# One strip of sorted rows through a pair of experts at once

## The diff under test

A strip now begins at the offset of a pair of experts and goes through both: the gates of the pair form one product with 128 output rows (64 per expert), the downs one product over 128 rows. ScalarE applies silu in PSUM to a group at once; VectorE then multiplies each strip by a mask in one operation: in the upper 64 rows a column counts if it lies below the first expert's count, in the lower 64 rows if it lies at or above it (a negated column number against a negated bound). There are 80 regular strips (20 groups) and still 64 overflow strips (16 groups), in another interleaving. Overflow weights come one pair at a time, all issued by SyncE, into a ring of two groups. The bounds of the overflow strips are stored to memory and loaded back to all rows. TensorE issues the first product two groups ahead. VectorE does one of the four chained copies of a group, ScalarE three; 16 instead of 8 of the weighings of the routed rows' coefficients are done ahead of the stage.

```diff
+NP = NE // 2
-FULL = NE // BLK
-EXTRA = 64
+FULL = NP // BLK
+EXTRA = SLOTS // P
-XIN, WSR, WOG = 10, 4, 4
+XIN, WSR, WOG = 10, 4, 2
+ZR, GR, YR = 3, 2, 3
+EARLY_WEIGHTS = 16
 for full in range(FULL):
     STEPS.append((full, None))
-    if full % 5 in (1, 4):
-        STEPS.append((None, full // 5 * 2 + full % 5 // 3))
+    if full % 5:
+        STEPS.append((None, full // 5 * 4 + full % 5 - 1))
...
# SyncE (the downs that GpSimd issued before are gone from GpSimd)
+            def load_extra_weights(o):
                 if o >= WOG:
                     sp.wait_ge(yg_done, AT_OVER[o - WOG] + 1)
...
                 for b in range(BLK):
-                    home = w_extra((2 * o + b // 2) % (2 * WOG))
-                    sp.dma_start(home[:, b % 2 * INTER:(b % 2 + 1) * INTER], gate_rows[bass.ds(at[b], P, 12), :]
-                                 ).then_inc(wov_gate[o % WOG], 16)
+                    for n in range(2):
+                        sp.dma_start(w_extra(o, b)[:, n * P:(n + 1) * P],
+                                     pair_rows[bass.ds(at[b] + n * WG, P, 2 * WG), :]
+                                     ).then_inc(wov_loaded[o % WOG], 16)
...
+            sp.dma_start(bound_dram.rearrange("a n -> n a"), tab_out[:, 2:3]).then_inc(bound_stored, 16)
...
+            sp.wait_ge(bound_stored, 16)
+            sp.dma_start(bound[:, NP:NP + EXTRA], bound_dram.to_broadcast((P, EXTRA))).then_inc(bound_loaded, 16)
...
# ScalarE
+            def block_silu(m):
+                act.wait_ge(zg_done, m + 1)
+                act.activation(ps[:, B_Z + m % ZR, :], ps[:, B_Z + m % ZR, :], ACT.Silu).then_inc(sg_done, 1)
...
-                for b in range(2, BLK):
+                act.wait_ge(yg_done, m + 1)
+                for b in range(1, BLK):
                     act.wait_ge(placed, m * BLK + b)
...
+            for m in range(XGROUPS):
+                if m + 2 < XGROUPS:
+                    block_silu(m + 2)
+                keep_y(m)
# VectorE
+            def block_gate(m):
+                dve.wait_ge(sg_done, m + 1)
+                if m >= GR:
+                    dve.wait_ge(yg_done, m - GR + 1)
+                full, over = STEPS[m]
+                first = full * BLK if over is None else NP + over * BLK
+                for b in range(BLK):
+                    cols = slice(b * P, (b + 1) * P)
+                    last = dve.scalar_tensor_tensor(
+                        out=g_blk[:, m % GR, cols], in0=column[:, :], scalar=bound[:, first + b:first + b + 1],
+                        in1=ps[:, B_Z + m % ZR, cols], op0=ALU.is_lt, op1=ALU.mult)
+                last.then_inc(g_done, 1)
...
+            block_gate(0)
+            for m in range(XGROUPS):
+                if m + 1 < XGROUPS:
+                    block_gate(m + 1)
+                keep_y(m)
+                for n in range(weighed, min(weighed + 1 + m % 2, ST * TOPK)):
+                    weigh(n)
+                    weighed = n + 1
# TensorE
+            def block_inner(m):
...
+                if m >= ZR:
+                    pe.wait_ge(g_done, m - ZR + 1)
...
+                if over is not None:
+                    pe.wait_ge(wov_loaded[over % WOG], 32 * BLK * (over // WOG + 1))
...
+            def block_down(m):
+                pe.wait_ge(g_done, m + 1)
+                if m >= YR:
+                    pe.wait_ge(placed, BLK * (m - YR + 1))
...
             block_inner(0)
             block_inner(1)
+            for m in range(XGROUPS):
+                if m + 2 < XGROUPS:
+                    block_inner(m + 2)
+                block_down(m)
```

More of the change, by code:

```diff
@@ L231, in w_full, with w_extra, of_pair @@
             return xn[:, 0:DT, :].rearrange("p t h -> p (t h)")[:, 0:2 * WG * P]
-        def w_extra(n):
+        def w_extra(over, b):
+            n = over % WOG * BLK + b
             home, at = (wmod_sb, n) if n < 3 else (proj_sb, n - 3) if n < 5 else (h2T, n - 5)
             return home[:, at * 2 * P:(at + 1) * 2 * P]
+        def of_pair(home, side):
+            return home.rearrange("p (e a) -> p a e", a=2)[:, side, :]
         def by_block(home, n):
@@ L249, in adaln_layer @@
         y_rows = nc.dram_tensor("expert_rows", (SLOTS, H), F32, kind="Internal").ap()
-        gate_rows = experts.rearrange("g p (c k) -> (g p c) k", k=INTER)
-        down_rows = experts.rearrange("g p (c k) -> (g p c) k", k=H)
+        bound_dram = nc.dram_tensor("bound_scratch", (1, EXTRA), F32, kind="Internal").ap()
+        pair_rows = experts.rearrange("g p (c k) -> (g p c) k", k=P)
         ps = ctx.enter_context(nc.psum_tensor("ps", [P, 8, BANK], F32))
@@ L284, in adaln_layer @@
         ws_loaded = [sem(f"ws_loaded{s}") for s in range(WSR)]
-        wov_gate = [sem(f"wov_gate{s}") for s in range(WOG)]
-        wov_down = [sem(f"wov_down{s}") for s in range(WOG)]
+        wov_loaded = [sem(f"wov_loaded{s}") for s in range(WOG)]
+        bound_stored = sem("bound_stored")
+        bound_loaded = sem("bound_loaded")
         y_stored = sem("y_stored")
@@ L354, in adaln_layer @@
         yt_kept_d = sem("yt_kept_d")
+        column_set = sem("column_set")
+        bound_ready = sem("bound_ready")
+        zsh_done = sem("zsh_done")
+        gsh_done = sem("gsh_done")
+        ysh_done = sem("ysh_done")
+        yg_kept = sem("yg_kept")
         zg_done = sem("zg_done")
+        sg_done = sem("sg_done")
         g_done = sem("g_done")
         yg_done = sem("yg_done")
-        yg_kept = sem("yg_kept")
         placed = sem("placed")
@@ L398, in first_columns, with full_pair, full_of @@
             return tab_i[0:1, 0, over * BLK + first:over * BLK + end]
-        def full_expert(m, b):
-            return divmod(SHARED + m * BLK + b, 2)
+        def full_pair(full, b):
+            return 1 + full * BLK + b
+        def full_of(group):
+            return (WG * group + WG - 2) // BLK
         def x_dram(a, g):
@@ L509, in _ @@
             group, over = WSR, 1
-            for n, (full, _) in enumerate(STEPS):
-                if over < EXTRA_GROUPS and (over < WOG or AT_OVER[over - WOG] <= SH_GROUPS + n - 1):
-                    load_extra_gates(over)
+            for n in range(XGROUPS):
+                while over < EXTRA_GROUPS and (over < WOG or AT_OVER[over - WOG] <= n):
+                    load_extra_weights(over)
                     over += 1
-                if group < WGROUPS and AT_FULL[(WG * 2 * (group - WSR + 1) - 1 - SHARED) // BLK] <= SH_GROUPS + n:
+                while group < WGROUPS and AT_FULL[full_of(group - WSR)] <= n:
                     load_full_weights(group)
@@ L672, in _ @@
             pool.memset(x_sorted[:, SLOTS:COLS], 0.0).then_inc(pad_set, 1)
[L674 to L690, removed]
             got = 0
@@ L844, in keep_x, with shared_silu, keep_y @@
                                bias=mod[:, M_COL[SB]:M_COL[SB] + 1], scale=cb_p1[:, :]).then_inc(xt_kept_a, 1)
[L846 to L858, removed]
+            def shared_silu(n):
+                act.wait_ge(zsh_done, n + 1)
+                act.activation(g_blk[0:INTER, n, :], ps[0:INTER, B_SH + n, :], ACT.Silu).then_inc(gsh_done, 1)
+            def block_silu(m):
+                act.wait_ge(zg_done, m + 1)
+                act.activation(ps[:, B_Z + m % ZR, :], ps[:, B_Z + m % ZR, :], ACT.Silu).then_inc(sg_done, 1)
+            def keep_y(m):
                 _, at = nc.values_load_multi_w_load_instructions(
-                    first_columns(m, 2, BLK), engines=(ACT_ENGINE,), min_val=0, max_val=COLS - P,
+                    first_columns(m, 1, BLK), engines=(ACT_ENGINE,), min_val=0, max_val=COLS - P,
                     skip_runtime_bounds_check_because=BOUNDED)
-                act.wait_ge(yg_done, n + 1)
-                for b in range(2, BLK):
+                act.wait_ge(yg_done, m + 1)
+                for b in range(1, BLK):
                     act.wait_ge(placed, m * BLK + b)
-                    act.activation(y_sorted[:, bass.ds(at[b - 2], P)],
-                                   ps[:, B_YG + n % 2 * 2 + b % 2, b // 2 * P:(b // 2 + 1) * P], ACT.Copy
-                                   ).then_inc(placed, 1)
+                    act.activation(y_sorted[:, bass.ds(at[b - 1], P)],
+                                   ps[:, B_YG + m % YR, b * P:(b + 1) * P], ACT.Copy).then_inc(placed, 1)
             def keep_turned(n):
@@ L879, in _ @@
             act.wait_ge(off_ready, 2)
-            act.wait_ge(tab_ready, 48)
-            act.wait_ge(yg_kept, SH_GROUPS)
+            act.wait_ge(tab_ready, 32)
             act.wait_ge(xt_kept_d, XT_GROUPS // 2)
[L883 to L887, removed]
+            block_silu(0)
+            block_silu(1)
+            for m in range(XGROUPS):
+                if m + 2 < XGROUPS:
+                    block_silu(m + 2)
+                keep_y(m)
             for n in range(0, XT_GROUPS, 2):
@@ L1149, in table @@
                 lo = slice(0, EXTRA)
+                first, both = of_pair(held[lo, :], 0), pairs[lo, 0, :]
```

(151 more changed lines are left out.)

150 lines of the change are left out of this document (62 added, 88 removed).

## What the kernel has to compute

```python
x = hidden_states.reshape(-1, H)                     # T = 2048, H = 128
logits = x @ router_w.T + expert_bias[None, :]       # 160 experts, INTER = 64
probs = jax.nn.sigmoid(logits)
top_w, top_idx = jax.lax.top_k(probs, TOP_K)         # TOP_K = 8
top_w = top_w / (jnp.sum(top_w, axis=-1, keepdims=True) + 1e-09)
top_w = top_w * ROUTED_SCALE
combine = combine.at[jnp.arange(T)[:, None], top_idx].set(top_w)
h1 = jax.nn.silu(jnp.einsum('th,eih->eti', x, w_gate))
h1w = h1 * combine.T[:, :, None]
routed = jnp.einsum('eti,ehi->th', h1w, w_down)
shared = jax.nn.silu(x @ w_gate_shared.T) @ w_down_shared.T
return (routed + shared).reshape(B, S, H)
```

## Baseline

| | |
|---|---|
| median of 3 runs | 459.03 us (456.47 to 462.05) |
| the profiled execution | 460.57 us, span 458.6 us |
| busy | PE 399.3 us (87%), DVE 334.3 (73%), ACT 305.7 (67%), POOL 240.5 (52%) |
| HBM | 77.79 MB read, 10.10 MB written |

### Its profile

One profiled execution on the slowest core, in us unless ns is written; L12 is line 12 of the kernel. 1 busy time (PEld: TensorE's weight loads), 2 busy tenths in 40 slices (PEclk: granted clock), 3 DMA queues, 4 the chain that ended last, 5 costly groups with the idle time before them and its releaser, 6 DMA issues.

```text
span 458.6 us, 8303 instructions
## 1 busy us (share of the span) xinstructions
PE 399.3 (87%) x2271; PEld 311.6 (68%) x2271; DVE 334.3 (73%) x680; ACT 305.7 (67%) x549; POOL 240.5 (52%) x286
## 2 busy tenths in 40 slices
PE   5686877999999999696999999996999889879982
PEld 4375666877888787475877777775867567656761
DVE  4999879788889999693445454454487877788985
ACT  3238935768778777564666666665478778788972
POOL 2579117877888873233333332200056768887750
PEclk8579999999999999998999999999999989999997
DMA  8100277999999999945555455534899999999962
GB/s 226 55 0 1 64 219 203 259 266 258 277 271 279 275 268 265 302 145 165 154 166 150 119 174 141 148 109 100 321 252 244 234 227 233 232 219 236 228 155 69
DMA packets 46330, 88.37 MB, mean 193 GB/s; under 512 B 17170, under 2 KB 21522, under 8 KB 46292
## 3 DMA queue, kind: packets, MB, share of 16 engines
q1 hardware_dynamic: 40004, 77.43, 62.9%
q0 software_dynamic: 6144, 10.50, 9.5%
q10 hardware_dynamic: 144, 0.00, 0.0%
HBM read 77.79 MB, written 10.10 MB: 192 GB/s over the span
## 4 chain that ended last, share of the span: by engine, by line
DVE 25%; PE 23%; DMA 22%; ACT 12%; issue 9%; POOL 3%; SPq 2%; DVEq 2%; ACTq 2%; POOLq 0%
PE ps L1496 9%; DVE arena L1267 7%; ACT arena L865 7%; DVE ps L1054 7%; DMA arena<-combine_scratch 7%; DMA xn<-combine_scratch 5%; DMA h2T<-combine_scratch 5%; PE ps L1509 4%; DVE g_lo L1060 4%; PE ps L1518 3%; PE ps L1666 2%; ACT ps L781 2%; DMA x_sb<-x 2%; POOL arena L647 1%; DMA arena<-expert_rows,row_idx 1%
## 5 line engine op out<-in xcount | busy, mean ns | idle before, releaser
L781 ACT ACTIVATE ps<-ps 128x1024 f32<-128x1024 f32 x80 | 80.7, 1009 | 39.9 <-PE ps L1496 38.3
L1060 DVE TENSOR_TENSOR g_lo<-ps,g_hi 128x1024 fp32r<-128x1024 f32 x81 | 98.2, 1213 | 1.3 <-ACT g_hi L794 1.3
L647 POOL DMA_INDIRECT arena<-expert_rows,row_idx x64 | 61.9, 968 | 58.2 <-issue 57.5
L794 ACT ACTIVATE g_hi<-ps 128x1024 fp32r<-128x1024 f32 x81 | 82.7, 1021 | 14.6 <-DVE ps L1054 14.6
L639 POOL DMA_INDIRECT dispatched<-xn,row_idx x64 | 62.3, 974 | 35.9 <-DVE row_idx L1117 18.9
L1267 DVE COPY arena<-ps 128x128 f32 x112 | 32.7, 292 | 56.7 <-ACT arena L865 43.5
L630 POOL TENSOR_TENSOR w_lo<-w_raw,w_hi 128x384 fp32r<-128x384 f32 x52 | 54.2, 1065 | 30.0 <-ACT w_hi L810 29.3
L1054 DVE TENSOR_TENSOR ps<-ps,arena 128x1024 f32<-128x1024 f32 x44 | 54.2, 1231 | 18.5 <-DMA arena<-combine_scratch 10.8
L1496 PE MATMUL ps<-h_hi,w_hi 128*128 128x512 f32 x162 | 53.9, 414 | 13.8 <-DVE g_lo L1060 12.7
L1518 PE MATMUL ps<-g_lo,w_hi 128*128 128x512 f32 x162 | 51.4, 399 | 4.2 <-DVE g_lo L1060 4.2
L865 ACT ACTIVATE arena<-ps 128x128 f32 x112 | 31.1, 277 | 35.2 <-DVE arena L1267 25.9
(11 more groups left out here) (216 smaller groups left out, 649.0 us busy)
## 6 DMA issues: line engine op xcount, KB each, us to landing
arena<-combine_scratch SPq DMA_DIRECT2D x88, 256.0 KB
h2T<-combine_scratch SPq DMA_DIRECT2D x48, 256.0 KB
w_raw<-experts SPq DMA_DIRECT2D x27, 384.0 KB
ws<-experts SPq DMA_DIRECT2D x21, 384.0 KB, 3.7
xn<-combine_scratch SPq DMA_DIRECT2D x24, 256.0 KB
expert_rows<-arena SPq DMA_DIRECT2D x16, 256.0 KB, 2.9
xn<-experts SPq DMA_DIRECT2D x6, 384.0 KB, 3.3
arena<-dispatched SPq DMA_DIRECT2D x8, 256.0 KB, 10.0
```

The costliest lines, as they stand in the source:

```text
L647: pool.indirect_dma_start(out=y_back(n, n + 1), out_offset=None, in_=y_rows[:, :], in_offset=bass.IndirectOffsetOnAxis(ap=row_idx[:, q, k: ...
L781: act.activation(slot(z), slot(z), ACT.Silu).then_inc(silu_done, 1)
L794: act.activation(g_hi[:, k % RING, :].rearrange("p (b n) -> p b n", b=2), slot(z), ACT.Copy).then_inc(hi_ready, 1)
L1060: dve.tensor_tensor(g_lo[:, k % RING, :].rearrange("p (b n) -> p b n", b=2), slot(z), g_hi[:, k % RING, :].bitcast(F32).rearrange("p (b n) ...
```

## Expected

Overflow-weight loads waiting for buffers were to bound the stage: three 29 us rounds, head 6.6 and tail 21 give about 115 us, 15 more than before; the entry adds about 2. Forecast 476 us, 8 in 10 between 462 and 492.

## Timing with the edit

New time over old: 1.128, so slower.

| | before | after |
|---|---|---|
| median | 459.4 us (456.5 to 464.7, 10 runs) | 518.9 us (515.2 to 524.0, 10 runs) |
| ratio after to before | | 1.128, 95% interval 1.123 to 1.134 |
| first product of the stage to the first strip turned back | 213.95 to 319.83: 105.9 us | 219.99 to 378.50: 158.5 us |
| what lies ahead of it | 213.95 us | 219.99 us |
| what lies behind it | 138.8 us | 136.1 us |

What follows compares the result with a forecast made beforehand.

Steps and rivals of the forecast that it cites:

- the engines could go faster: Expert stage: 36 groups at 2.2 us, 79 us; as the opposing case, kernel 440 us; chance of faster 0.12.
- the overflow loads would stand in series with the products: Overflow groups: the buffer is released only one step (2.2 us) before its weights are wanted; the load takes about 6 us.
- the round of nine steps: Expert stage, five regular and four overflow groups: 29 us instead of 19.8, three such rounds in the stage.
- two loops: Within a run of four overflow groups: load 6 us plus 2.2 us, so 8.2 us each where two steps should cost 4.4.
- The five steps between them: Rest of the nine steps in the expert stage, beside 2 x 8.2 us: 12.6 us.
- the price of the products: TensorE's two products per group: the second priced like the first, 2 x 1.09 = 2.2 us.
- The entry: Ahead of the stage: bounds sent through memory, eight more weighings and four more issues add about 2 us.
- The range's upper end: Whole kernel: 492 us, top of the 462 to 492 us range held 8 in 10; slower had 0.80.

## Review

### Why the prediction was right in direction and wrong in size

The main cause of the 59.5 us is that TensorE waits 60.9 us for weights in this stage, because the buffers for them come free too late for a first product that runs two steps ahead. With the first product one step ahead, and nothing else altered, the kernel took 471.5 instead of 518.9 us and the waits fell to 23.2 us (the kernel before: 461.0 us on the chip of that run, 459.4 us on the first).

- **That the engines could go faster was right.** The forecast put a group at 2.2 us and the stage at 79 us if nothing was waited for. Without the overflow loads the stage took 95.6 us, of which 19.4 are waits for the other weights. The products of a step take 1.78 us at the upper level of the clock, less than forecast; the chained copies 1.75 us, as forecast.
- **That the overflow loads would stand in series with the products was right.** The forecast named the mechanism (two buffers, a first product two steps ahead, overflow groups at every second step) and put the load at 6 us: half a microsecond to the first issue, eight issues by SyncE, two to land. In the trace a load took 6.1 to 6.8 us in nine of the ten that TensorE waited for, and 7.7 in one. With a ring of four, 37.4 us of waiting for overflow weights became 2.4.
- **The failed term is the round of nine steps (five regular, four overflow), put at 29 us; the three measured 39.9, 44.8 and 37.5.** Its two loops in which an overflow load waits for the overflow group before last to release its buffer were put at 8.2 us each and took 9.8 to 10.6. The five steps between them were put at 12.6 us, all but at the engines' pace, and took 19.4, 24.4 and 18.0: most of the miss lies there. In the one of 24.4, 10.1 us are waits for regular weights and 14.3 products. Two things were left out of the sum.
- **First, the regular weights, whose wait the forecast put at nothing without a word.** They too lie in a ring, four buffers of three pairs, so twelve pairs. Before, a regular step used two pairs (four experts) and the ring covered six steps; a step now uses four pairs, the ring covers three, and the first product runs two steps ahead. Besides, SyncE issues them behind the overflow groups' transfers, up to 3.4 us after their buffer is free. TensorE waited 23.5 us for them in the changed kernel, and still 19.4 us in one without overflow loads. Moving their issue to GpSimd, with the ring of four, took the kernel from 491.4 to 472.3 us.
- **Second, the price of the products.** The forecast took 2.2 us for the two products of a step. In the trace they took 1.78 us early in the stage and often 3.4 to 3.8 us later, after TensorE had begun to stand idle for 3 to 5 us at a time; a first and second product of 1.71 us each, twice 0.89 but for a few per cent, stand where the granted clock is 0.50, its lower level (1.2 instead of 2.4 GHz). The stage's mean granted clock was 0.81, and PE was busy for 94.5 us; without the overflow loads it was 0.95 and 73.0 us. These 21.5 us follow from the waits rather than cause them: extra products in the waiting time lifted the clock to 0.93, and the kernel still took 518.9 us. How much the clock alone is worth stays open, since the extra products cost time too.
- **The entry was put at 2 us and cost 6.0 in the profile.** The store of the 64 bounds to memory took 7.8 us to land and the load of them back 3.9, and VectorE does not free the first banks for the turning of the rows before it has them: the turning began at 207.31 instead of 200.45 us. The other kernels with this entry began the stage between 215.9 and 223.5 us (213.95 before), so the 6.0 is one of a spread; none left the way through memory out.
- **The range's upper end, 492 us, allowed for none of these together.** The forecast's 115 us are 79 us of products and 36 of waiting for overflow weights; the trace has 94.5 us of products, 37.4 of waiting for overflow weights and 23.5 for regular ones. So the wait that was foreseen came in the size foreseen, and the products and the regular weights make 39 of the 43.5 us by which the stage missed the forecast.

The Trainium skill, in "Perfetto Trace Analysis", section Optimization Strategy, reads consistent bubbles on the engine that should be saturated as a possible lack of room for the next tile. This case's trace agrees: 17 waits of the same kind, 60.9 us, which more buffers (42.0 us) or an earlier release (23.2 us) shorten.

The Trainium skill says in "DMA: Bandwidth & Descriptors", section Issuing engines are not separate DMA queues, that issuing from several engines saves only the sequencer's time to issue. The trace agrees, but the time saved is not small here: eight issues by SyncE take 4.0 us, longer than the 3.6 us in which a regular load lands, and with GpSimd as a second issuer the kernel with the ring of four became 19.1 us shorter. The section also says that transfers interleave on the same DMA engines, whoever issues them; the regular ones landed after 3.6 us beside the others and after 3.2 us alone.

### What to carry to other kernels

When a step is made to do twice the work, count every ring again in steps: the time from the release of a buffer to the use of its new content is the ring's length less the look-ahead less one, in steps that are now fewer, and it must cover issue and landing of the load. Here two buffers at every second step and a look-ahead of two left 4 - 2 - 1 = 1 step, a look-ahead of one left two. A deeper look-ahead takes from that time as surely as a smaller ring does. Loads of two kinds that one engine issues in order wait for each other's issues, even when their own buffer is free; look at the queue of the issuing engine, not only at the load that is waited for.

### What the runs showed of the hardware

The issue of one transfer by SyncE took 0.333 us for 128 rows of 512 B and 0.543 us for 256, and the landing 1.9 and 2.6 us: with two transfers joined, a group's load took 5.75 us on average where it had taken 6.44, though four issues of eight were gone. A store of 64 numbers of 4 B from 64 partitions to memory took 7.8 us to land, and 7.5 to 9.2 us in the profiles of the other kernels with it. A step of four strips began 1.79 us after the one before, whether its products were 64 or 128 rows wide (264.95 to 266.74 before; 228.79 to 230.58 after, both at the upper level of the clock). In the timeline the four wider second products last 1.06 us, nearly the 1.09 forecast, and the four narrower ones 0.71; but the next products begin 0.9 us after the wider ones, so adding up such lengths, as the forecast did, priced the step too high.
